# Cross-attention and routed experts on one core: batch 0's queries prepared apart, and VectorE work of the first iterations given to POOL

### What does this kernel compute?

```
x = x + attention(layernorm(x), ctx)     # x: 8 x 100 x 256, ctx: 8 x 361 x 256, 16 heads of 16
x = x + ffn(layernorm(x))                # 8 experts, the top 2 of each token, one shared expert
attention: Q = x1 Wq + bq; K = ctx Wk + bk; V = ctx Wv + bv
           softmax(Q K^T / sqrt(16)) V Wo + bo
```

### What does the change do?

The queries are prepared in three groups, batch 0, batches 1 to 3 and batches 4 to 7, where there were two halves. Batch 0's x is loaded by a DMA of its own, first of all; its LayerNorm, projection, cuts and stacking come ahead of the other groups. The transfers are reordered: the weights of the queries and the small biases ahead of the rest of x, the weights of the values behind the context of batch 1. Each half of batch 0's keys is stacked right after its own store. POOL makes its numbers (iotas) and clears the shift rows of the second query stack behind its third key split, cuts the queries of batches 4 to 7, and adds the output bias to x. VectorE no longer does the last two. The last query projection and the context transposes of batch 2 move in among batch 0's maxima, and PSUM banks are given out anew.

```
+        QUERIES = [range(1), range(1, HB), range(HB, B)]
...
             def store_q(half, m):
-                cols = slice(half * HALF, (half + 1) * HALF)
-                sp.wait_ge(s_qp, KC * half + m + 1)
+                cols = query_cols(half + 1)
+                sp.wait_ge(s_qp, KC * (half + 1) + m + 1)
...
+            sp.dma_start(x_all[:, 0, :], x[0]).then_inc(d_x[0], 16)
             sp.dma_start(wkv_sb[:, 0, :, :], wk.rearrange("(c p) n -> p c n", p=P)).then_inc(d_wkv[0], 16)
             sp.wait_ge(s_const, 2)
             load_ctx(at(0))
-            for first, last in ((0, 96), (96, SQ)):
-                sp.dma_start(x_all[first:last, :, :], x[:, first:last, :].rearrange("b q d -> q b d")).then_inc(d_x, 16)
-            sp.dma_start(wkv_sb[:, 1, :, :], wv.rearrange("(c p) n -> p c n", p=P)).then_inc(d_wkv[1], 16)
             sp.dma_start(wq_sb[:, :, :], wq.rearrange("(c p) n -> p c n", p=P)).then_inc(d_wq, 16)
...
+            for first, last in ((0, 96), (96, SQ)):
+                sp.dma_start(x_all[first:last, 1:B, :], x[1:B, first:last, :].rearrange("b q d -> q b d")).then_inc(d_x[1], 16)
             load_ctx(at(1))
+            sp.dma_start(wkv_sb[:, 1, :, :], wv.rearrange("(c p) n -> p c n", p=P)).then_inc(d_wkv[1], 16)
...
             store_k(at(0), 0)
+            stack_k(at(0), 0)
             store_k(at(0), 1)
-            stack_k(at(0), 0)
+            stack_k(at(0), 1)
+            store_k(at(1), 0)
             store_q(0, 0)
-            store_k(at(1), 0)
             store_q(0, 1)
-            stack_k(at(0), 1)
             store_k(at(1), 1)
             stack_q_parts(0)
             stack_k(at(1), 0)
...
# POOL
+            def add_bias():
+                gp.wait_ge(s_bias, 1)
+                gp.wait_ge(s_xn, B)
+                gp.tensor_tensor(x_all[:, :, :], x_all[:, :, :], out_bias[:, :].unsqueeze(1).to_broadcast([SQ, B, D]),
+                                 ALU.add).then_inc(s_biased, 1)
+
+            def cut_query(g, m):
+                cols = query_cols(g)
+                gp.wait_ge(s_qf, KC * g + m + 1)
+                gp.tensor_tensor(qr[:, m, cols], qf[:, m, cols], qp[:, 0, m, cols], ALU.subtract).then_inc(s_qcut, 1)
+                gp.wait_ge(s_qcut, 2 * m + 1)
+                gp.tensor_copy(qp[:, 1, m, cols], qr[:, m, cols]).then_inc(s_qcut, 1)
+                gp.wait_ge(s_qcut, 2 * m + 2)
+                gp.tensor_tensor(qp[:, 2, m, cols], qr[:, m, cols], qp[:, 1, m, cols], ALU.subtract).then_inc(s_qp, 1)
...
             split_k(at(0))
-            gp.wait_ge(s_qp, KC)
-            for n in range(1, 5):
-                split_k(at(n))
+            split_k(at(1))
+            pad_values(1)
+            add_bias()
+            for m in range(KC):
+                cut_query(2, m)
+            split_k(at(2))
+            gp.wait_ge(s_kp, 3 * KC)
+            gp.memset(qst[1][ONES:ONES + PARTS, :, :].bitcast(F32), 0.0).then_inc(s_noshift, 1)
+            gp.wait_ge(s_noshift, 1)
+            numbers()
+            gp.wait_ge(s_iota, 5)
+            split_k(at(3))
+            split_k(at(4))
...
# PE
+            xn_transposes(0)
             ctx_transposes(at(0))
+            for m in range(KC):
+                query(0, m)
             pe.wait_ge(s_wkv_lo, 1)
             for m in range(KC):
                 project_k(at(0), m)
             ctx_transposes(at(1))
-            xn_transposes(0)
+            pe.wait_ge(s_select, 1)
+            pe.wait_ge(s_qf, KC)
+            for n in range(G):
+                select_heads(n)
             project_k(at(1), 0)
+            pe.wait_ge(s_sel_ev, G)
+            xn_transposes(1)
             for m in range(KC):
-                query(0, m)
+                query(1, m)
             project_k(at(1), 1)
+            xn_transposes(2)
...
             for h in range(H):
                 if h % HM == 0:
                     pe.wait_ge(d_kst[0][h // HM], 16 * len(RUNS))
                 max_scores(at(0), h, first_max_banks)
+                if h == 0:
+                    ctx_transposes(at(2))
                 if h in (1, 3, 5):
                     project_v(at(1), [h // 2])
-                if h in (8, 10):
-                    project_k(at(2), (h - 8) // 2)
+                if h in (6, 11):
+                    if h == 6:
+                        pe.wait_ge(s_qf, 2 * KC)
+                    query(2, h // 11)
+                if h == 9:
+                    pe.wait_ge(s_ct_lo, 3 * KC)
+                if h in (9, 13):
+                    project_k(at(2), h // 13)
...
# VectorE, maxima_and_shifts
-                    if h in (3, 6) and b.n == 1:
-                        cut_query(1, h // 3 - 1)
-                    if h == HM and b.n == 2:
-                        ve.wait_ge(s_bias, 1)
-                        link(ve.tensor_tensor(x_all[:, :, :], x_all[:, :, :],
-                                              out_bias[:, :].unsqueeze(1).to_broadcast([SQ, B, D]), ALU.add))
```

More of the change, by code:

```diff
@@ L274, in xattn_ffn @@
         max_banks += [4 + (h - MID.stop) % 2 for h in range(MID.stop, H)]
-        first_max_banks = [4 + h % 2 for h in range(H)]
-        sel_banks = (0, 1, 2, 0)
-        first_mt_bank, *mt_bank = [b[ONES:ONES + PARTS, 0:HM * SQ // 2].bitcast(BF16) for b in (bank[3], bank[7], bank[0])]
+        first_max_banks = [2 + h % 2 for h in range(H)]
+        first_mt_bank, *mt_bank = [b[ONES:ONES + PARTS, 0:HM * SQ // 2].bitcast(BF16) for b in (bank[1], bank[7], bank[0])]
         g_bank = bank[6:8]
@@ L301, in xattn_ffn @@
         s_noshift = sem("shift_rows_zeroed")
+        s_vpad = sem("value_rows_padded")
+        s_qcut = sem("query_cut_chain")
+        s_biased = sem("x_plus_bias")
         s_step = sem("shift_chain")
@@ L307, in xattn_ffn @@
         s_iota = sem("iota_ready")
-        d_x = sem("x_in")
+        d_x = [sem(f"x_in{i}") for i in range(2)]
         d_wkv = [sem("wk_in"), sem("wv_in")]
@@ L425, in xattn_ffn @@
         O0 = 2
+        xnT_banks = (0, 2, 2)
+        q_banks = (2, 0, 0)
         block = ctx.enter_context(nc.Block())
@@ L431, in half_batches, with query_cols @@
             return range(half * HB, half * HB + HB)
+        def query_cols(g):
+            return slice(QUERIES[g][0] * SQ, (QUERIES[g][-1] + 1) * SQ)
         def tokens(part, c, first, last):
@@ L608, in _, with ones_rows @@
             gp.wait_ge(s_kones, 2)
-            for i in range(2):
+            def ones_rows(i):
                 gp.memset(kst[i][ONES:ROWS, :, SK - 1:SK], 1.0).then_inc(s_kones, 1)
                 gp.memset(kst[i][ONES:ROWS, :, 0:SK - 1].bitcast(F32), pair_of_ones).then_inc(s_kones, 1)
-            gp.wait_ge(s_kones, 6)
-            gp.memset(qst[1][ONES:ONES + PARTS, :, :].bitcast(F32), 0.0).then_inc(s_noshift, 1)
-            gp.wait_ge(s_noshift, 1)
             def rstd_of(round_, batches):
@@ L619, in rstd_of, with pad_values @@
                 gp.tensor_tensor(rstd[:, cols], var_eps[:, cols], half_neg[0:SQ, cols], ALU.pow).then_inc(s_rstd, 1)
[L621 to L626, removed]
+            def pad_values(i):
+                gp.wait_ge(s_const, 3 + i)
                 v = vaug[i][:, TC - 1, :, :].rearrange("p h d -> p (h d)")
                 gp.affine_select(out=v, in_=v, compare_op=ALU.is_ge, fill=0.0, base=LAST - 1,
-                                 pattern=[[0, 2 * D]], channel_multiplier=-1).then_inc(s_gp, 1)
@@ L630, in _ @@
[L630 to L635, removed]
@@ L636, in _ @@
-            gp.affine_select(out=earlier[:, :], in_=earlier[:, :], compare_op=ALU.is_gt, fill=0.0, base=0,
-                             pattern=[[1, SQ]], channel_multiplier=-1).then_inc(s_iota, 1)
-            gp.wait_ge(s_iota, 5)
+                                 pattern=[[0, 2 * D]], channel_multiplier=-1).then_inc(s_vpad, 1)
+            def add_bias():
[3 more added lines that the diff above has]
+                                 ALU.add).then_inc(s_biased, 1)
@@ new lines, in numbers @@
+            def numbers():
+                gp.iota(count_i[:, :], pattern=[[1, P]], base=0, channel_multiplier=0).then_inc(s_iota, 1)
+                gp.iota(start_i[:, :, :], pattern=[[0, E], [P, VK]], base=0, channel_multiplier=0).then_inc(s_iota, 1)
+                gp.iota(part_i[:, :], pattern=[[0, 1]], base=0, channel_multiplier=1).then_inc(s_iota, 1)
+                gp.iota(ids_i[:, :, :], pattern=[[-SQ * TOPK, B], [-1, TOPK]], base=IDTOP, channel_multiplier=-TOPK
+                        ).then_inc(s_iota, 1)
+                gp.wait_ge(s_rconst, 1)
+                gp.affine_select(out=earlier[:, :], in_=earlier[:, :], compare_op=ALU.is_gt, fill=0.0, base=0,
+                                 pattern=[[1, SQ]], channel_multiplier=-1).then_inc(s_iota, 1)
@@ L639, in split_k @@
+            gp.wait_ge(s_gp, 1)
+            ones_rows(0)
+            gp.wait_ge(s_kones, 4)
+            rstd_of(1, QUERIES[0])
+            gp.wait_ge(s_rstd, 1)
+            ones_rows(1)
+            gp.wait_ge(s_kones, 6)
```

(152 more changed lines are left out.)

### What does the profiler show before the change?

One profiled execution on the slowest core, in us unless ns is written; L12 is line 12 of the kernel. 1 busy time (PEld: TensorE's weight loads), 2 busy tenths in 40 slices (PEclk: granted clock), 3 DMA queues, 4 the chain that ended last, 5 costly groups with the idle time before them and its releaser, 6 DMA issues.

```text
span 290.2 us, 6535 instructions
## 1 busy us (share of the span) xinstructions
PE 236.6 (82%) x2312; PEld 185.7 (64%) x2312; DVE 203.4 (70%) x548; ACT 146.6 (51%) x333; POOL 137.7 (47%) x148
## 2 busy tenths in 40 slices
PE   2669986879799999999897969677559999999940
PEld 1558765657587677777575647445338888888720
DVE  7695385776946867767996778957965666655586
ACT  5436645447527667494655554375113555554310
POOL 8694323510843506646342087832084577774400
PEclk9959998899959999999999986777978999999985
DMA  7928999689799895939699531120014122340045
GB/s 181 239 70 179 200 197 180 162 224 175 132 181 224 154 250 98 268 48 265 97 200 198 168 111 28 44 94 0 0 57 92 56 96 79 84 109 27 1 158 181
DMA packets 41073, 38.51 MB, mean 133 GB/s; under 512 B 4373, under 2 KB 37153, under 8 KB 41042
## 3 DMA queue, kind: packets, MB, share of 16 engines
q1 hardware_dynamic: 39122, 33.83, 54.0%
q0 software_dynamic: 1920, 4.27, 5.3%
HBM read 29.14 MB, written 9.92 MB: 135 GB/s over the span
## 4 chain that ended last, share of the span: by engine, by line
PE 61%; DVE 27%; issue 4%; DMA 3%; ACT 3%; SPq 0%; POOL 0%; POOLq 0%; DVEq 0%
PE bank L1313 13%; DVE negm L1442 7%; PE bank L960 6%; PE bank L994 6%; PE bank L983 5%; PE bank L1336 4%; PE bank L1019 4%; PE bank L1011 4%; DMA x_all<-in_x_dram 3%; PE bank L1002 2%; PE bank L1042 2%; PE bank L1062 2%; PE bank L1340 2%; ACT qst L767 2%; PE bank L1323 2%
## 5 line engine op out<-in xcount | busy, mean ns | idle before, releaser
L1442 DVE TENSOR_REDUCE negm<-bank 100x1 f32<-100x361 f32 x128 | 63.7, 528 | 34.4 <-PE bank L994 34.2
L775 ACT ACTIVATE probs<-bank 128x400 f32<-128x400 f32 x96 | 45.6, 511 | 28.8 <-PE bank L1011 27.8
L994 PE MATMUL bank<-kst,qst 115*100 115x361 bf16 x128 | 37.5, 331 | 8.9 <-DVE negm L1442 6.9
L644 POOL TENSOR_TENSOR kr<-kf,kp 128x361 f32<-128x361 f32 x14 | 12.0, 859 | 49.6 <-ACT kp L751 49.5
L1011 PE MATMUL bank<-qst,kst 115*128 115x100 bf16 x384 | 32.6, 215 | 3.6 <-ACT qst L767 3.6
L1313 PE MATMUL bank<-w_experts,xTb 128*128 x120 | 32.2, 405 | 0.6 <-issue 0.6
L1011 PEld LDWEIGHTS bank<-qst,kst 115*128 115x128 bf16 x384 | 23.8, 101 | 12.1 <-ACT qst L767 4.8
L700 POOL DMA_INDIRECT xg<-xn_rows,row_in x20 | 21.8, 1089 | 18.7 <-DVE row_in L1673 12.9
L1680 DVE TENSOR_TENSOR hid<-bank,sil 128x256 f32<-128x256 f32 (+1 forms) x28 | 11.9, 424 | 23.3 <-ACT sil L815 23.3
L706 POOL DMA_INDIRECT expert_rows<-yr,row_out x20 | 20.2, 1008 | 16.8 <-DVE yr L1700 12.8
L815 ACT ACTIVATE sil<-bank 128x256 f32<-128x256 f32 (+1 forms) x28 | 10.8, 385 | 34.1 <-PE bank L1313 34.1
(11 more groups left out here) (189 smaller groups left out, 488.8 us busy)
## 6 DMA issues: line engine op xcount, KB each, us to landing
kst<-k_parts SPq DMA_DIRECT2D x32, 270.8 KB, 5.4
w_experts_raw<-in_L_ffn_w_dram SPq DMA_DIRECT2D x24, 256.0 KB, 5.4
k_parts<-kp SPq DMA_DIRECT2D x14, 270.8 KB, 6.3
cx<-in_ctx_dram SPq DMA_DIRECT2D x8, 256.0 KB, 6.2
yb<-expert_rows SPq DMA_DIRECT2D x8, 200.0 KB
kst<-k_parts SPq DMA_DIRECT2D x16, 90.2 KB, 6.5
qst<-q_parts SPq DMA_DIRECT2D x7, 200.0 KB, 5.1
q_parts<-qp SPq DMA_DIRECT2D x4, 300.0 KB, 5.6
```

The source lines that it names most:

```text
L775: act.activation(probs[g % 2][:, c, :], s_bank[c][:, 0:GQ], ACT.Exp, scale=SCALE).then_inc(s_exp, 1)
L994: pe.matmul(bank[banks[h]][0:SQ, 0:SK], queries(b, 0, ROWS, h), kst[b.odd][0:ROWS, h, 0:SK], start=True, stop=True).then_inc(s_m_mm, 1)
L1442: ve.tensor_reduce(negm[:, h:h + 1, 0], bank[banks[h]][0:SQ, 0:SK], AX_X, ALU.max, negate=True).then_inc(s_m_rd, 1)
```

### How fast was the old version?

| | |
|---|---|
| median of 3 runs | 295.69 us (295.24 to 296.06) |
| profiled execution, its own time | 291.93 us |
| its span | 290.2 us |
| TensorE (PE) busy | 236.6 us, 82% |
| VectorE (DVE) busy | 203.4 us, 70% |
| ScalarE (ACT) busy | 146.6 us, 51% |
| POOL busy | 137.7 us, 47% |
| chain that ended last | PE 61%, DVE 27%, issue 4%, DMA 3%, ACT 3% |

### What happened to the run time?

Run time went up by 2.0%.

The changed kernel takes 300.26 us (median of 4 runs, 299.45 to 300.52) beside 295.88 us before on the same chip. The ratio is 1.0197, interval 1.0153 to 1.0240: about 2% slower, where 289.2 us was forecast. The ratio compares the fast executions of the two kernels alone (single executions of the kernel before took from 292 to 304 us), so it is not the quotient of the two medians. The profiled execution took 300.04 us, its span is 298.3 us.

The account below looks back on a forecast made before the run. It took the landing of batch 1's keys and query copies as the gate, then VectorE work that TensorE waits for: 0 + 3 + 3.9 = 6.9 us, less about 0.4, so 295.7 - 6.5 = 289.2 us, range 285.5 to 294.0.

Parts of the forecast that it names:

- Batch 1 can start between 48 and 50 us, so the prologue counts as nothing, less 0.4 us: Prologue: batch 1's maxima, gated by key and query transfers, start at 48 to 50 us; credit 0, about 0.4 us lost.
- Batch 0's maxima start about 3 us earlier: Prologue: batch 0's row maxima start about 3 us earlier, as only a quarter of the first queries is needed.
- 3 us saved in the iteration of batch 0 when VectorE loses the query cuts: Batch 1's maxima: without six query cuts between VectorE's reductions, TensorE's waits of 1.39 and 1.50 us shrink; 3 us saved.
- The iteration of batch 1 falls from 21.4 to about 17.5 us without the bias addition: Iteration from 66.03 to 87.39: moving the 2.47 us bias addition from VectorE to POOL saves 3.9 us.
- The slower outcome that the prediction named: SyncE's key stores and POOL's work delay batches 1 and 2's stacks by over 7 us, near 298 us; slower 0.09.

### Why was the prediction wrong?

The main cause of the slowdown is SyncE's order: it issues every transfer of this stretch in program order, and it stood for stores to land while loads that TensorE needed next were queued in the program behind those waits. With two edits of that order alone (both key stores of batch 0 issued ahead of the first stack as before, and the second query stack moved behind the loads of one iteration) and all else of the change left in, the kernel went from 1.0197 to 0.9927 of the time before (interval 0.9871 to 0.9983). The first edit alone, which only puts back the order of before, gave 1.0054 (0.9998 to 1.0109), the second alone 1.0108 (1.0031 to 1.0186). The second place is in the kernel before as well: the change did not make it, but uncovered it.

Two steps of the prediction failed, by about the same amount. It let the iteration of batch 1 open 2.6 us earlier (3 saved, 0.4 lost), and it opened 3.05 us later, 5.65 us off; and it let that iteration become 3.9 us shorter, and it became 1.84 us longer, 5.74 us off.

- **"Batch 1 can start between 48 and 50 us, so the prologue counts as nothing, less 0.4 us": wrong, the first step that failed.** Its maxima started at 53.87, 5.15 us later than before. TensorE was ready for them at 48.80 instead of 47.41, and then waited 5.07 us for batch 1's stacked keys where it had waited 1.31. The prediction had seen that SyncE now waits for batch 0's key stores in turn, and had put 0.4 us on the whole: the second key store took 5.20 us from issue to landing there, and the query stores behind it another 5.87 us. The query stack went out 6.31 us later (40.14 against 33.83), and the key stack behind it 6.32. With the old order put back the query stack went out at 35.62, and no transfer held up batch 1's maxima.
- **"Batch 0's maxima start about 3 us earlier": right in kind, without worth.** They started at 32.24 instead of 34.51. But the last query projection and a set of context transposes now lie among them, and from there until TensorE was ready for batch 1 it took 16.56 us instead of 12.90. With the old store order alone that stretch took 16.40 us; it began at 35.02 there, and batch 1's maxima still began at 51.42, 2.7 us later than before.
- **"3 us saved in the iteration of batch 0 when VectorE loses the query cuts": roughly right.** From the first of batch 1's maxima to the next iteration it took 15.21 us instead of 17.31, so 2.1 us less.
- **"The iteration of batch 1 falls from 21.4 to about 17.5 us without the bias addition": the second step that failed; the relief came, but a wait that the prediction had left out took its place.** The iteration's own work took 16.8 us (69.08 to 85.90), and 16.79 us in the run with only the query stack moved. Then TensorE waited 6.38 us for batch 5's context. That load went out at 82.92 instead of 78.55, behind the second query stack and its wait for the query stores, and took 9.32 us instead of 7.1, so it landed at 92.24 instead of 85.65, while TensorE was ready at 85.90 instead of 87.39. Before, the load had landed 1.74 us before TensorE came to it; the prediction took the next limit to be TensorE itself and did not look at when the loads of the next iteration were issued. The 21.4 us themselves were partly the clock of that execution: with the bias addition in place and the same wait for it, but a granted clock of 1.00 instead of 0.73 behind it, the iteration took 18.97 us in the kernel before with the context load moved. At that clock the addition was worth about 2.2 us (an estimate, 18.97 less 16.8), not 3.9.
- **The wait belongs to the place in SyncE's order, not to one load.** With the context load alone moved ahead of the query stack, a wait of 5.16 us came back for the keys of batch 3, and the time stayed at 299.27 us. With the query stack itself moved back both waits were gone, and the iterations of batches 1 and 2 took 16.79 and 16.82 us with the same transfers. So the transfers fit in that stretch; part of the cost came back one iteration later, which took 19.45 instead of 16.83 us.
- **The slower outcome that the prediction named, stacks pushed back by SyncE's serial stores and POOL's new work, near 298 us: half of it is what happened.** SyncE's half held. POOL's is not what cost the time: with its bias addition and query cuts in place and only SyncE eased, the kernel took 291.92 us beside 295.06 before. There POOL's work held up the store of batch 2's keys (50.98 instead of 43.90), but TensorE waited for no transfer that the profile names from 46 to 125 us.

The sum by the openings of the iterations: batch 1's was 3.05 us late, batch 2's 4.89, batch 3's 6.44, batch 4's 6.48. The step from 4.89 to 6.44 is TensorE's lower clock right after its wait of 6.38 us (last section). The other 1.6 of the 8.1 us between the two profiled spans arose behind that, and were not followed. The medians differ by only 4.4 us, since the profiled execution of the kernel before, 291.93 us, was one of its fastest.

Even eased, the change is worth little: the kernel before, with only the load of batch 5's context issued earlier, ran at 0.9917 (0.9855 to 0.9979), which the 0.9927 of the eased change can't be told from. How much of the change's relief would be left beside an equally eased kernel before was not tried.

### What carries over to other kernels?

When work is taken from an engine on the path, look next at when the loads of the coming iteration are issued, since they may have been hidden behind that work; here, in the traces, 4.6 us were freed and 6.4 us of waiting took their place. On a queue that issues in order, issue all stores that are ready before the first wait for one of them, and put what is needed soonest ahead of a wait whose own result is needed late. A step "this chain gets one more wait" has to be priced with a landing time under load, not with a few tenths of a microsecond: the same second key store of batch 0 landed 2.8 us after its issue before, ahead of the first stack, and 5.20 us after, behind it. And what a stretch costs in a single trace should be read together with its granted clock.

### What did the runs show of the hardware?

A store to DRAM that SyncE waits for is dear in a busy stretch: batch 0's first key store landed 2.78 us after its issue, the second, behind the loads of the first stack, 5.20 us, the later of the two query stores of the second group 8.06 us. The Trainium skill, page "DMA: Bandwidth & Descriptors", section "Anatomy of one DMA — SWDGE (gpsimd) path", says that a semaphore wait happens on the issuing sequencer before dispatch, and that the DMA engines themselves don't wait. The trace agrees on SyncE's queue, though the section is headed for GpSimd's: nothing was issued between 26.62 and 31.47 us. From 20 to 48 us the busy share of the DMA engines was 0.72, where it had been 0.95.

A wait can also cost beyond its length. After the 6.38 us of idleness at the opening of batch 2's iteration the granted clock was 0.50, the lower of the two levels (1.2 GHz), from 92.28 to 96.28 us; in the first 4 us of the same iteration before, without a wait, it was 1.00. The same matmuls, first before, then after:

```profile
88.16 0.72 PE L1019 MATMUL bank<-probs,vaug 128*32 128x100 f32 x24
```

```profile
93.76 1.23 PE L1064 MATMUL bank<-probs,vaug 128*32 128x100 f32 x24
```

The iteration took 18.35 us instead of 16.80, and 16.82 us in the changed kernel with the query stack moved, where the wait is gone. Not every slow stretch has such a wait just ahead of it: the six matmuls of a key projection at the start of batch 1's maxima took 2.25 us after the wait of 5.07 us, but also 2.15 us in the kernel before, after 1.31 us, and 2.18 us with the old store order, after none. Nor is every wait followed by the lower clock: behind the 1.94 us at the bias addition the granted clock was 0.73 from 75 to 85 us in the kernel before, and 1.00 behind 1.95 us in the same kernel with one load moved.
